# A staged eight-layer kernel: loads on a semaphore of their own, a shorter 4-bit decode, and rows scattered in the last stage

**Profile.** The page is one execution under the profiler, slowest core; times in us unless marked ns, Lnnn a source line. Parts: engine busy times, 40 slices in busy tenths (PEclk is TensorE's granted clock), DMA queues, the critical chain, the costliest instruction groups (busy, mean ns, idle before and its releaser), DMA issues. The chain is left out here.

```text
span 953.1 us, 9406 instructions
## 1 busy us (share of the span) xinstructions
PE 625.7 (66%) x2822; PEld 398.8 (42%) x2825; DVE 693.3 (73%) x1419; ACT 318.1 (33%) x543; POOL 155.0 (16%) x158
## 2 busy tenths in 40 slices
PE   5408998999973432389928488988970454339970
PEld 3303554555543431256817355555450222326540
DVE  5996699979969573597586759798859887843433
ACT  4004436545412321123234164655620322313210
POOL 0000001211200000344242001100114122014315
PEclk9759999999987655599968689999995565559995
DMA  8400002553558023134420032433527100013314
GB/s 238 101 13 0 7 0 45 88 89 66 89 127 244 0 61 136 39 108 125 101 61 17 1 88 53 96 77 86 133 45 175 46 1 1 22 37 94 93 60 128
DMA packets 57952, 71.17 MB, mean 75 GB/s; under 512 B 14920, under 2 KB 41424, under 8 KB 56752
## 3 DMA queue, kind: packets, MB, share of 16 engines
q1 hardware_dynamic: 45072, 42.53, 15.6%
q0 software_dynamic: 12832, 28.06, 14.9%
HBM read 43.43 MB, written 10.35 MB: 56 GB/s over the span
## 5 line engine op out<-in xcount | busy, mean ns | idle before, releaser
L521 PE MATMUL ps<-hT,regA 128*128 128x512 f32 x256 | 115.3, 593 | 1.3 <-ACT hT L437 1.3
L1855 PE MATMUL ps<-regA,regD 128*34 128x256 f32 x256 | 69.6, 395 | 16.3 <-DVE h L1973 10.8
L521 PEld LDWEIGHTS ps<-hT,regA 128*128 128x128 f32 x256 | 48.4, 190 | 52.1 <-issue 46.5
L532 PE MATMUL ps<-regA,regC 128*128 128x256 f32 x256 | 62.7, 388 | 6.8 <-DVE regC L651 5.3
L692 POOL DMA_DIRECT2D yssm<-regB x19 | 22.9, 1204 | 245.5 <-DVE regB L644 240.6
L532 PEld LDWEIGHTS ps<-regA,regC 128*128 128x128 f32 x256 | 46.7, 190 | 31.6 <-DVE regC L651 21.2
L447 ACT ACTIVATE regC<-ps 128x512 f32<-128x512 f32 x32 | 19.1, 597 | 91.1 <-PE ps L521 86.4
L1711 ACT ACTIVATE regA<-ps 128x512 f32<-128x512 f32 x64 | 38.1, 596 | 30.8 <-PE ps L1841 29.9
L636 DVE TENSOR_TENSOR_SCAN regB<-regB 128x512 f32<-128x512 f32 x38 | 44.5, 1212 | 2.8
L1242 POOL DMA_INDIRECT regA<-h_rows,regA x31 | 29.5, 952 | 73.6 <-DVE regA L1490 43.1
L1953 DVE TENSOR_REDUCE regC<-ps 128x4 f32<-128x960 f32 x64 | 39.7, 683 | 1.6 <-PE ps L1808 1.6
(11 more groups left out here) (400 smaller groups left out, 1524.9 us busy)
## 6 DMA issues: line engine op xcount, KB each, us to landing
yssm<-regB POOLq DMA_DIRECT2D x19, 512.0 KB, 5.0
regC<-bc_rows SPq DMA_DIRECT2D x26, 256.0 KB, 3.8
yssm<-regC POOLq DMA_DIRECT2D x13, 512.0 KB, 6.9
regB<-in_L_w SPq DMA_DIRECT2D x4, 1088.0 KB, 11.7
y_rows<-regA SPq DMA_DIRECT2D x31, 128.0 KB, 2.4
y_rows<-regB SPq DMA_DIRECT2D x23, 128.0 KB, 1.7
regB<-in_L_w SPq DMA_DIRECT2D x1, 2176.0 KB, 12.9
regC<-in_L_W SPq DMA_DIRECT2D x2, 1024.0 KB, 10.5
```

The costliest lines, as they stand in the source:

```text
L521: m = nc.tensor.matmul(ps[:, 2 + 2 * (u % 2) + j, :], w[:, k * 2048 + c * P:k * 2048 + (c + 1) * P], hT[:, k, hf * HALF:(hf + 1) * HALF], ...
L532: m = nc.tensor.matmul(ps[:, t // 2, (t % 2) * D:(t % 2 + 1) * D], itm[:, u % 2, t * P:(t + 1) * P], WDv[:, c // 2, c % 2, :], start=(c == ...
L1855: m = nc.tensor.matmul(ps[0:VW, 6 + j % 2, (n % 2) * S:(n % 2 + 1) * S], vaug[:, 2 * b + kt, hd, :], prob[:, n % 4, kt * S:(kt + 1) * S], ...
```

**Timings so far.**

- median of 3 runs: 966.0 us (963.3 to 970.25)
- the profiled execution's own time: 954.89 us
- its span in the trace: 953.1 us
- PE busy: 625.7 us (66%)
- DVE busy: 693.3 us (73%)
- ACT busy: 318.1 us (33%)
- POOL busy: 155.0 us (16%)
- mean granted TensorE clock: 0.814 of full speed

**Computes.**

```python
# stage 0: simple attention; stage 1: FFN with 4-bit weights (and stage 6's Mamba scan is computed beside it)
Wg, Wu, Wd = (dequant_nvfp4(packed, scales))      # value = LUT[code] * scale, 32 codes to a scale
out = einsum('tn,hn->th', gelu(x @ Wg.T) * (x @ Wu.T), Wd)
dt  = softplus(einsum('brl,dr->bdl', dt_low, dt_proj_w) + dt_proj_b)   # step sizes of the scan
# stage 3: 16 experts and a shared one, top 2 of softmax(x @ Wr.T + bias)
# stage 4: cross attention; its key weights are centred ahead of time, in stage 3
# stage 7: 8 experts of width 176, top 2
out = einsum('end,ne->nd', eo, tw)                # each token: two weighted expert rows
```

**Modification.**

1. The weights of stage 4 that are centred in stage 3 keep the semaphore w4_loaded (7 loads). The mask, the norm weights and the 16 small loads of the bias columns get a semaphore of their own, which is waited for only where keys get their weights late in stage 3; these 21 loads are issued after the layer norm's rows are stored.
2. The 4-bit decode works on 32-bit words: one shift left and arithmetic shift right, one mask, one multiplication, in place of two shift-and-mask operations on 16-bit words, an OR and the multiplication. The two halves of the down weights are decoded in units 0 and 1 of stage 1; what stood in units 0 to 8 there moves on, and softplus takes four units in place of six.
3. Softplus's polynomial is evaluated as a product of five quadratic factors. ScalarE computes the squares, VectorE adds and multiplies.
4. In stage 7 GpSimd scatters each block's result rows to the place of their token, six blocks behind the gathers; at the end SyncE loads the rows in 16 direct loads. Stage 3 keeps its form.

```diff
@@ decode
-                lo16 = raw[i].bitcast(U16).rearrange("p (n two) -> p n two", two=2)[:, :, 0]
-                v.mark(nc.vector.tensor_scalar(code, lo16, 9 - 4 * par, 0x0E00,
-                                               ALU.logical_shift_left, ALU.bitwise_and))
-                v.link(nc.vector.tensor_scalar(sign, lo16, 12 - 4 * par, 0x8000,
-                                               ALU.logical_shift_left, ALU.bitwise_and))
-                v.link(nc.vector.tensor_tensor(code, code, sign, ALU.bitwise_or))
-                half = code.bitcast(FP16)
+                v.link(nc.vector.tensor_scalar(code, raw[i], 28 - 4 * par, 19,
+                                               ALU.logical_shift_left, ALU.arith_shift_right))
+                v.link(nc.vector.tensor_scalar(code, code, 0x8E00, None, ALU.bitwise_and))
+                half = code.bitcast(FP16).rearrange("p (n two) -> p n two", two=2)[:, :, 0]
@@ stage 0, VectorE
-                    dequant_on_vector(dve, v, dq, s_pk, range(2, 6))
+                    dequant_on_vector(dve, v, dq, s_pk, range(2, 4))
@@ stage 1
-            SP = 3
-            SCAN0 = SP + 3 * KD
+            SP = 5
+            SCAN0 = SP + 2 * KD
@@ stage 1, ScalarE, step_exponent
+                        act.wait_ge(s_dt, k + 1)
+                        for i in range(NQ):
+                            n = k * NQ + i
+                            if n >= 2:
+                                act.wait_ge(s_sqd, n - 1)
+                            nc.scalar.activation(sqr[:, n % 2, :], dt[:, k, :], ACT.Square, bias=sqc[:, i:i + 1]).then_inc(s_sq, 1)
@@ stage 1, TensorE, down
+                        if u < 2:
+                            pe.wait_ge(s_down_w, u + 1)
@@ stage 1, VectorE, softplus
-                            v.link(nc.vector.tensor_scalar(q, t, -0.5, None, ALU.add))
-                            v.link(nc.vector.tensor_scalar(w, q, L[LDEG], L[LDEG - 1], ALU.mult, ALU.add))
-                            v.link(nc.vector.tensor_tensor(w, w, q, ALU.mult))
-                        for c in {0: (8, ), 1: (7, 6, 5, 4), 2: (3, 2, 1)}[part]:
-                            v.link(nc.vector.scalar_tensor_tensor(w, w, L[c], q, ALU.add, ALU.mult))
-                        if part == 2:
-                            v.link(nc.vector.scalar_tensor_tensor(w, w, L[0], t, ALU.add, ALU.mult))
+                        for i in ((0, 1, 2), (3, 4))[part]:
+                            n = k * NQ + i
+                            dve.wait_ge(s_sq, n + 1)
+                            v.link(nc.vector.scalar_tensor_tensor(w, sqr[:, n % 2, :], QUADS[i][1], t if i == 0 else w,
+                                                                  ALU.add, ALU.mult))
+                            dve.sem_inc(s_sqd, 1)
+                        if part == 1:
                             dve.wait_ge(s_max, k + 1)
-                            v.link(nc.vector.tensor_tensor(t, w, zpos[:, k, :], ALU.add))
+                            v.link(nc.vector.scalar_tensor_tensor(t, w, L[LDEG], zpos[:, k, :], ALU.mult, ALU.add))
@@ stage 1, VectorE, the units
-                        if u == 0:
+                        if u < 2:
+                            dequant_on_vector(dve, v, code, s_pk, (4 + u,))
+                            dve.sem_inc(s_down_w, 1)
+                        elif u == 2:
                             split_rows_1()
-                        elif u == 1:
+                        elif u == 3:
                             split_rows_2()
@@ stage 3, loads
-        LOADS4 = 12 + 16
+        LOADS4, LOADN4 = 7, 5 + 16
-        def load_bv4(sp):
+        def load_norms4(sp):
...
-                    sp.dma_start(bvc[g * HD:(g + 1) * HD, j, :], cols[g], allow_slow_non_contiguous=True).then_inc(s_w4, 16)
+                    sp.dma_start(bvc[g * HD:(g + 1) * HD, j, :], cols[g], allow_slow_non_contiguous=True).then_inc(s_n4, 16)
@@ stages 3 and 7; scatter is set for stage 7 alone
-            NG, NY = 4, 4
+            NG, NY = (6, 6) if scatter else (4, 4)
+            LAG = 6
@@ SyncE
+                    if scatter:
+                        for j in range(NY):
+                            sp.wait_ge(s_st[j], 16 * len(range(j, NB, NY)))
+                        for t in range(NT):
+                            for k in range(2):
+                                r = NB * P + k * T + t * P
+                                sp.dma_start(yk[:, k, t, :], y_rows[r:r + P, :]).then_inc(s_yk[t], 16)
@@ GpSimd
+                        if scatter and i >= LAG:
+                            b = i - LAG
+                            pool.wait_ge(s_yo, b + 1)
+                            nc.gpsimd.indirect_dma_start(y_rows, bass.IndirectOffsetOnAxis(outid[:, b:b + 1], 0),
+                                                         yo[:, b % NY, :], None).then_inc(s_st[b % NY], 16)
@@ VectorE, the rows' numbers
+                    if scatter:
+                        v.link(nc.vector.scalar_tensor_tensor(unused, ps[:, 6, 32:64], 0.0, spare, ALU.is_equal, ALU.mult))
+                        v.link(nc.vector.tensor_tensor(low_id, ps[:, 6, 0:32], unused, ALU.add))
+                        v.link(nc.vector.scalar_tensor_tensor(slot_f, ps[:, 6, 32:64], float(P), low_id, ALU.mult, ALU.add))
+                        v.link(nc.vector.tensor_scalar(slot_i, slot_f, float(-NB * P % T), None, ALU.add))
+                        v.mark(nc.vector.tensor_copy(outid, slot_f))
+                        nc.vector.tensor_scalar(rowid.bitcast(I32), slot_i, T - 1, None, ALU.bitwise_and).then_inc(s_rid, 1)
+                        v.settle()
+                        dve.sem_inc(s_rid, 1)
@@ late in stage 3, VectorE, affine_keys
+                        dve.wait_ge(s_n4, 16 * LOADN4)
```

More of the change, by code:

```diff
@@ L6 @@
 from contextlib import ExitStack
+import numpy as np
 import concourse.bass as bass
@@ L28 @@
 I32 = mybir.dt.int32
+I16 = mybir.dt.int16
 F32R = mybir.dt.float32r
@@ L99, in build @@
         h_rows = nc.dram_tensor("h_rows", (T, D), F32).ap()
-        y_rows = nc.dram_tensor("y_rows", (31 * P, D), F32).ap()
+        y_rows = nc.dram_tensor("y_rows", (31 * P + 2 * T, D), F32).ap()
         bias3 = sb("bias3", [P, 16])
@@ L188, in build @@
         WG, WU, WD = (regA[:, i * 4096:(i + 1) * 4096] for i in range(3))
-        raw = [regB[:, i * 2048:(i + 1) * 2048].bitcast(I32) for i in range(3)]
-        scl = [regB[:, (3 + i) * 2048:(4 + i) * 2048] for i in range(3)]
+        raw = [regB[:, i * 2048:(i + 1) * 2048].bitcast(I32) for i in (0, 1, 3)]
+        scl = [regB[:, i * 2048:(i + 1) * 2048] for i in (2, 5, 4)]
+        s_pk = [sem(f"packed_{nm}") for nm in ("gate", "up", "down")]
         WDv = WD.rearrange("p (c a n) -> p c a n", c=NHC // 2, a=2)
@@ L201, in dequant_on_vector @@
         def dequant_on_vector(dve, v, dq, s_pk, pieces):
-            code, sign = dq
+            code = dq
             for n in pieces:
@@ L231, in stage0 @@
             nmx, den = ar.take([NT]), ar.take([NT])
-            dq = [ar.take([4 * HALF], U16), ar.take([4 * HALF], U16)]
+            dq = ar.take([4 * HALF], I32)
             s_c, s_x, s_in = sem("s0_context"), sem("s0_x"), sem("s0_constants")
@@ L236, in stage0 @@
             s_exp, s_att, s_hTp, s_hT = sem("s0_exp"), sem("s0_att"), sem("s0_hTp"), sem("s0_hT")
-            s_pk = [sem(f"s0_pk{i}") for i in range(3)]
             s_aTp, s_aT, s_mix, s_v = sem("s0_aTp"), sem("s0_aT"), sem("s0_mix"), sem("s0_v")
@@ L350, in build @@
         LDEG = len(L) - 1
+        upper = [z for z in np.roots(L[::-1]) if z.imag > 0]
+        assert len(upper) == LDEG // 2
+        QUADS = [(float(-upper[i].real - 0.5), float(upper[i].imag ** 2)) for i in (3, 2, 0, 1, 4)]
+        NQ = len(QUADS)
         def stage1():
@@ L368, in stage1 @@
             sA, sB = arP.take([T]), arP.take([T])
-            zpos = arP.take([KD, T])
-            bcf = arP.take([T])
+            arQ = Arena(regB[:, 3 * 2048:5 * 2048])
+            zpos, sqr = arQ.take([KD, T]), arQ.take([2, T])
             in_w = arB.take([KD * P])
@@ L376, in stage1 @@
             self_ = arB.take([NBC])
-            bc32 = arB.take([T])
+            bc32, bcf = arB.take([T]), arB.take([T])
+            code = arB.take([4 * HALF], I32)
+            sqc = arB.take([NQ])
+            s_down_w, s_sqc, s_sq, s_sqd = (sem("s1_" + n) for n in ("down_weights", "sq_bias", "sq", "sq_used"))
             s_bc32, s_bcd, s_late, s_softp = sem("s1_bc32"), sem("s1_bc_stored"), sem("s1_late"), sem("s1_softplus")
@@ L450, in _ @@
                             nc.scalar.activation(alog, alog, ACT.Exp).then_inc(s_A, 1)
+                        if u == 2:
                             act.wait_ge(s_bcs, 1)
@@ L458, in _ @@
                             nc.scalar.copy(alog_late[:, :, :], alog).then_inc(s_late, 1)
-                        if u in (2, 4):
-                            step_exponent(u // 2 - 1)
+                        if u in (SP - 1, SP + 1):
```

(79 more changed lines are left out.)

**Forecast.** It took VectorE to bound stage 0, TensorE stage 1, the bias-column wait stage 3 and the gathers the end. Gains 15.5 + 0 + 15 + 9 = 39.5 gave 926.5, with new collisions 928 us, range 916 to 943.

**Outcome.** The kernel now needs 3.1% less time.

The changed kernel took 936.1 us in the median (931.46 to 939.21), the kernel before 965.0 us (963.3 to 970.25). The ratio is 0.9688 with a 95% interval of 0.9631 to 0.9744: 29 us faster.

A forecast was written before the change was run, and what follows sets the result against it.

The forecast's parts named there:

- Stage 0, said to give 15.5 us: VectorE's decode in stage 0: two pieces leave, four others each lose a 1.2 us operation; 15.5 us gained.
- Stage 1, said to cost nothing, give or take 4: In stage 1 TensorE is busy 39.71 of 40 us, so VectorE's saving and new decode change nothing: 0 us, give or take 4.
- the bubble at ScalarE's squares: In stage 1, a possible bubble where ScalarE squares ahead of the next gelu; no size given.
- Stage 3, said to give 15 us: Centring in stage 3 no longer waits for the last bias columns and ends before the router's logits: about 15 us gained.
- The last stage, said to give 9 us: At the end, direct loads replace 16 gathers, ending near 939 not 949.25; longer row calculation takes back 1: 9 us gained.
- The way to a slower kernel, by a lower clock in all of stage 1: Stage 1's unevenly fed TensorE drops from clock 1.00 to about 0.8, costing 45 us, ending at 972 us; slower: chance 0.02.

**Why the prediction was right in its direction and 8 us too low.**

The main cause of the 29 us is shown by putting each part alone into the kernel before. The decode and softplus part alone brought 12.0 us (955.43 against 967.42), the stage-3 semaphores alone 10.0 us (957.45), the scatter in the last stage alone 7.2 us (960.21). These sum to 29.2; the whole change brought 28.9 (936.1 against 965.0). Each part's gain is known only within 3 to 7 us to either side, so all that this shows is that nothing large was lost between the parts. The prediction was 928 us, from a sum of 926.5.

- **Stage 0, said to give 15.5 us: it gave 17.** A 32-bit shift over 2048 words took the 1.22 us of the 16-bit one, a piece fell from 5.98 to 4.84 us, two pieces left, and the stage fell from about 60.2 us (mean of four traces with its old form) to 43.3 (mean of three with the changed one). VectorE bound the stage to its end, as said.
- **Stage 1, said to cost nothing, give or take 4: it cost 4.5 us.** This step failed, and it is about half of what the sum missed. The mean of four traces with the old form is 213.1 us, of three with the changed one 217.5. The argument was that a TensorE busy 39.71 of 40 us hides whatever VectorE does. But the busy share does not say how late VectorE's next product may come before TensorE has to wait for it. In the changed kernel TensorE did 109 matmuls in a stretch of 40 us where it had done 119. The larger part of the cost is the split softplus: up to the first scan TensorE waited 5.6 us for VectorE's products in place of 3.2, because five squares now stand between two gelus on ScalarE, which come 11.8 us apart, and VectorE waited 3.18 us for each of the gelus behind them. With the decode put back into stage 0, stage 1 still took 214.1 us, 2.2 more than the two traces of the old form that, like this one, had no stretch of matmuls at a lower clock in it. The decode itself held TensorE for about 1 us (1.12 in the changed kernel). The last 1 us or so is matmuls at the lower clock, 1.7 to 2.9 us in each of the three traces of the new form but in only two of the four of the old, so it isn't shown to be the change's. The prediction named the bubble at ScalarE's squares but gave it no price. That the squares make it is argued from the timelines; no run has the squares alone.
- **Stage 3, said to give 15 us: it gave 9 to 12.** The mechanism was right. Centring waited 2.90 us instead of 16.10, and VectorE began on the logits 15.97 us into the stage instead of 27.89: 11.9 us. The term was mis-sized by 3 us, because it took the end of the logits as fixed. They took 7.01 us in place of 4.10, all at the lower of TensorE's two clock levels (granted clock 0.50, where it was 0.89 on average before). That the clock has just two states, 1.2 and 2.4 GHz, is also what the Trainium skill says, page "TensorE: Matmul & The Clock Gate", section "What's actually happening"; this trace's level of 0.50 agrees. Other traces with the old loads show some 4 to 7 us for these matmuls, so the one trace of before was also lucky here. The kernel with all of the change but this part took 947.88 us, 12 us more than the whole, and its gain over the kernel before, each measured beside it, was 9.4 us smaller than the whole's.
- **The last stage, said to give 9 us: it gave 8.** The mean of five traces with the gathers is 128.9 us, of three with the scatter 120.9; alone it was worth 7.2 us. From VectorE's last copy of a block's rows to the end of the last addition 14.5 us passed in place of 25.1, and this 10.6 is close to the 10 in the sum (from 949.25 to 939), of which a longer row calculation was to take back 1. In the changed kernel's one trace 3 us of it went to logits at the lower clock and a longer row calculation, and 3 more to short pauses in the block loop.
- **The way to a slower kernel, by a lower clock in all of stage 1, did not come.** In the changed kernel's trace the granted clock stayed at 1.00 over its units from 88 us on; what came was the short stretch at 69.51 us, 1.7 us longer than elsewhere.

The whole was also easy to misread after the fact. The two profiled spans differ by 19.6 us, and stage 3 takes the same in both, which looks as if its gain had been given back. It was not: in the trace of before the eight shared units of stage 3 took 11.9 us, while in the four other traces with the same loads and gathers they took 15.1 to 24.1 us, and the profiled execution was 954.89 us where timed ones took 963.3 to 970.25.

**What to carry to other kernels.**

A semaphore shared by loads of different urgency makes the first user wait for the last load: the wait of 16.10 us fell to 2.90 by splitting it, with no computation moved. A TensorE that is busy for 99% of a stretch doesn't prove that work added to another engine is free: count matmuls per stretch before and after, and look at the order in which the engine that feeds it does its instructions. When a profiled execution is shorter than all timed ones, take other traces of the same stage before a missing gain is explained.

**What the runs showed of the hardware.**

TensorE stood almost still for some 10 us (busy 1.50 of 10.00 us) in one trace while indirect gathers ran that it has no part in; in six of seven traces with them the same stretch was 3 to 12 us longer than without a pause. Holding the gathers until TensorE was done made the kernel before 5.8 us faster (963.09 against 968.93 us, 0.992 to 0.9961), although they then started 129.7 us into the stage, where they start at 117.9 to 120.1 in the other traces with the old loads. How much of the 5.8 us came from the missing pauses isn't shown: in the one trace with the gathers held, stage 4 was 3 us shorter than in any other as well. A 32-bit shift or mask over 128 x 2048 took VectorE 1.22 us, no more than the 16-bit one. Behind a wait of 3 to 3.5 us, TensorE's matmuls ran at the lower clock in four of the eight traces (1.99 us became 2.5 to 3.8) and at the full one in the other four.
